# Value product of masked attention: one product of 128 keys, or two halves of 64 queries

## The edit

Each head's 128 queries are taken as two halves of 64. The three products over `v` become six of 256 columns: the first half of the queries takes the earlier block's values as before, the second half takes its own block's values instead. What is left to correct then lies in 64 keys for each half: for the first half its own keys 0 to 63, added; for the second the earlier block's keys 64 to 127, subtracted. So `vd` is multiplied by `side`, which is 1 in partitions 0 to 63 and -1 in 64 to 127, and the three corrections become three pairs of products that contract 64 partitions each, the first of a pair in partitions 0 to 63 and one PSUM bank, the second in partitions 64 to 127 and the bank beside it. The output, in two banks, is read with a rearranged pattern, and the mask of the probabilities is made by halves, two instructions in place of one.

```diff
 WINDOW = 128
+HALF = P // 2
 THETA = 10000.0
...
         ident = table(4)
-        own_keys_turned = table(6).unsqueeze(1).to_broadcast([P, GQ, P])
+        keys_turned = [table(6)[:, 0:HALF].unsqueeze(1).to_broadcast([P, GQ, HALF]),
+                       table(5)[:, HALF:P].unsqueeze(1).to_broadcast([P, GQ, HALF])]
         cT = sb("cT", [P, KT, B])
...
         vT = sb("vT", [P, S])
+        side = sb("side", [P, 1])
         probs = sb("probs", [P, GQ, P])
...
         p_s = ps("p_s", [P, GQ, 2 * P])
-        p_t = ps("p_t", [P, 2, 512])
-        p_o = ps("p_o", [P, 512])
+        p_to = ps("p_to", [P, 3, 512])
+        p_t, p_o = p_to[:, 0:2, :], p_to[:, 2, :]
+
+        p_oo = p_to[:, 1:3, 0:GQ * HALF]
         p_w = ps("p_w", [P, 512])
...
         swapped, sin_done, rope_sum = sem("swapped"), sem("sin_done"), sem("rope_sum")
+        side_ready = sem("side_ready")
         rope_hi, rope_done, v_hi = sem("rope_hi"), sem("rope_done"), sem("v_hi")
...
             return kT[half][:, :] if PROJ[i] == "K" else q2[parity][half][:, PIECE[PROJ[i]], :]
+
+        def queries(tile, a):
+
+            return tile.rearrange("p (h n) -> p h n", h=GQ)[:, :, a * HALF:(a + 1) * HALF]
+
+        def both(tile):
+
+            return tile.rearrange("p (h a n) -> p a h n", h=GQ, a=2)

...
                                     pe.wait_ge(v_lo_done, step(G, b) + 1)
-                                mm = pe.matmul(p_o[:, :], v[a][:, max(r - 1, 0), :], pT[w][:, 0, :],
-                                               start=(i == 0), stop=(r == 0 and i == 2))
+                                for part in range(2):
+                                    mm = pe.matmul(p_oo[:, part, :], v[a][:, max(r - 1 + part, 0) if r else 0, :],
+                                                   queries(pT[w][:, 0, :], part), start=(i == 0), stop=(r == 0 and i == 2))
                             if r == 1:
...
                                         pe.wait_ge(lo_placed, placed_at(G, b, r) + 1)
-                                    mm = pe.matmul(p_o[:, :], vd[a][:, r - 1, :], pT[w][:, 1, :], start=False, stop=(i == 2))
+                                    for part in range(2):
+                                        rows = slice(part * HALF, (part + 1) * HALF)
+                                        mm = pe.matmul(p_oo[:, part, :], vd[a][rows, r - 1, :],
+                                                       queries(pT[w][rows, 1, :], part), start=False, stop=(i == 2))
                             mm.then_inc(pv_done, 1)
...

+                    if isinstance(k, int) and k == 0:
+                        act.wait_ge(side_ready, 2)
                     act.wait_ge(maxed, k + 1)
...
                                 act.wait_ge(vd_ready, step(G, b) + 1)
-                                nc.scalar.copy(vd[0][:, :, :], v_diff[:, :, :]).then_inc(vd_hi, 1)
+                                nc.scalar.mul(vd[0][:, :, :], v_diff[:, :, :], side[:, 0:1]).then_inc(vd_hi, 1)
                             for i in blocks[r][0]:
...
                             act.wait_ge(pv_done, k + 1)
-                            nc.scalar.copy(oT[0][:, :], p_o[:, :]).then_inc(o_hi, 1)
+                            nc.scalar.copy(both(oT[0][:, :]), p_oo.rearrange("p a (h n) -> p a h n", h=GQ)).then_inc(o_hi, 1)
                             if r == 0 and b == 0:
...

+                nc.vector.memset(side[0:HALF, :], 1.0).then_inc(side_ready, 1)
+                nc.vector.memset(side[HALF:P, :], -1.0).then_inc(side_ready, 1)
                 dve.wait_ge(c_exped, 1)
...

+                    if isinstance(k, int) and k == 0:
+                        dve.wait_ge(side_ready, 2)
                     dve.wait_ge(scores_ready, k + 1)
...
                     for half, placed in zip(pT, (hi_placed, lo_placed)):
-                        nc.vector.tensor_tensor(half[:, 1, :].rearrange("p (h n) -> p h n", h=GQ),
-                                                half[:, 0, :].bitcast(F32).rearrange("p (h n) -> p h n", h=GQ),
-                                                own_keys_turned, ALU.mult).then_inc(placed, 1)
+                        for part in range(2):
+                            ins = nc.vector.tensor_tensor(queries(half[:, 1, :], part), queries(half[:, 0, :].bitcast(F32), part),
+                                                          keys_turned[part], ALU.mult)
+                        ins.then_inc(placed, 1)

...
                     dve.wait_ge(o_hi, k + 1)
-                    nc.vector.tensor_tensor(oT[1][:, :], p_o[:, :], oT[0][:, :].bitcast(F32), ALU.subtract).then_inc(o_done, 1)
+                    nc.vector.tensor_tensor(both(oT[1][:, :]), p_oo.rearrange("p a (h n) -> p a h n", h=GQ),
+                                            both(oT[0][:, :].bitcast(F32)), ALU.subtract).then_inc(o_done, 1)

...
                                 dve.wait_ge(vd_hi, step(G, b) + 1)
-                                nc.vector.tensor_tensor(vd[1][:, :, :], v_diff[:, :, :], vd[0][:, :, :].bitcast(F32),
-                                                        ALU.subtract).then_inc(vd_lo, 1)
+                                nc.vector.scalar_tensor_tensor(out=vd[1][:, :, :], in0=v_diff[:, :, :], scalar=side[:, 0:1],
+                                                               in1=vd[0][:, :, :].bitcast(F32), op0=ALU.mult,
+                                                               op1=ALU.subtract).then_inc(vd_lo, 1)
                             for i in tail(r, 0) if idle else []:
...
                         pool.sem_inc(pool_seen, 1)
-                        nc.gpsimd.affine_select(half[:, 1, :].rearrange("p (h n) -> p h n", h=GQ),
-                                                half[:, 0, :].bitcast(F32).rearrange("p (h n) -> p h n", h=GQ),
-                                                pattern=[[0, GQ], [1, P]], compare_op=ALU.is_ge, fill=0.0,
-                                                base=0, channel_multiplier=-1).then_inc(placed, 1)
+                        nc.gpsimd.affine_select(queries(half[:, 1, :], 0), queries(half[:, 0, :].bitcast(F32), 0),
+                                                pattern=[[0, GQ], [1, HALF]], compare_op=ALU.is_ge, fill=0.0,
+                                                base=0, channel_multiplier=-1)
+                        nc.gpsimd.affine_select(queries(half[:, 1, :], 1), queries(half[:, 0, :].bitcast(F32), 1),
+                                                pattern=[[0, GQ], [-1, HALF]], compare_op=ALU.is_ge, fill=0.0,
+                                                base=-(HALF + 1), channel_multiplier=1).then_inc(placed, 1)

```

## The computation

```python
h = layernorm(x) * (1 + ca) + sa
q, k, v = rope(h @ wq), rope(h @ wk), h @ wv      # 32 query heads, 8 key/value heads, 128 wide
scores = einsum('bqhgd,bshd->bhgqs', q, k) * 128 ** -0.5
allowed = (j <= i) & (j > i - 128)
attn = softmax(where(allowed, scores, neg))
out = einsum('bhgqs,bshd->bqhgd', attn, v) @ wo
x = x + ga * out
# then a second layer norm, the base layer and 8 low-rank experts (2 per row)
```

## Where the time went without the edit

| | before |
|---|---|
| time, median of 3 runs | 1548.01 us (1546.1 to 1548.27) |
| profiled execution | 1544.95 us, span 1543.2 us |
| TensorE products (PE) | 1459.2 us busy, 95%, 7376 instructions |
| weight loads (PEld) | 1200.9 us, 78% |
| VectorE (DVE) | 1082.3 us, 70% |
| ScalarE (ACT) | 794.4 us, 51% |
| GpSimd (POOL) | 818.1 us, 53% |
| chain that ended last | PE 69%, DVE 10%, issue 7%, POOL 6%, ACT 6% |
| granted TensorE clock, mean | 0.983 |

### Profiler output for the unedited kernel

The page is one execution under the profiler, slowest core; times in us unless marked ns, Lnnn a source line. Parts: engine busy times, 40 slices in busy tenths (PEclk is TensorE's granted clock), DMA queues, the critical chain, the costliest instruction groups (busy, mean ns, idle before and its releaser), DMA issues.

```text
span 1543.2 us, 23432 instructions
## 1 busy us (share of the span) xinstructions
PE 1459.2 (95%) x7376; PEld 1200.9 (78%) x7376; DVE 1082.3 (70%) x1786; ACT 794.4 (51%) x2109; POOL 818.1 (53%) x701
## 2 busy tenths in 40 slices
PE   5899999999999999998999999999999999986687
PEld 5488888888888888877788888888888888875565
DVE  6777667766776776777667767677766767777784
ACT  1355555555555555555555555555555555544231
POOL 2555455545455546456555555465554555457354
PEclk9999999999999999999999999999999999998799
DMA  9101010100101010101002010101010101110011
GB/s 354 53 28 42 27 41 27 41 27 27 41 0 48 20 41 27 41 28 41 28 1 66 3 41 27 41 27 41 27 41 27 41 27 41 55 62 1 0 55 55
DMA packets 48811, 64.09 MB, mean 42 GB/s; under 512 B 5756, under 2 KB 22268, under 8 KB 48776
## 3 DMA queue, kind: packets, MB, share of 16 engines
q1 hardware_dynamic: 48776, 63.67, 12.6%
HBM read 59.47 MB, written 4.19 MB: 41 GB/s over the span
## 4 chain that ended last, share of the span: by engine, by line
PE 69%; DVE 10%; issue 7%; POOL 6%; ACT 6%; DMA 1%; POOLq 0%; DVEq 0%; SPq 0%; ACTq 0%
PE ring L417 25%; PE p_w L545 18%; PE p_s L424 11%; PE p_o L524 4%; POOL kT_lo L1213 3%; PE p_o L533 3%; PE p_t L455 3%; POOL swap L1209 3%; ACT p_s L673 3%; DVE p_s L892 2%; DVE nmax L894 1%; ACT swap L660 1%; ACT swap L659 1%; PE ring L494 1%; DVE acc L862 1%
## 5 line engine op out<-in xcount | busy, mean ns | idle before, releaser
L417 PE MATMUL ring<-hT,wq_s_hi 128*128 128x512 f32 x1024 | 326.1, 395 | 4.4 <-DVE hT L954 3.2
L1209 POOL TENSOR_TENSOR swap<-swap,tab 128x512 f32<-128x512 f32 x129 | 167.7, 1300 | 269.3 <-ACT swap L660 269.1
L673 ACT ACTIVATE p_s<-p_s,nmax 128x128 f32<-128x128 f32 x512 | 174.5, 341 | 178.2 <-DVE nmax L894 178.2
L883 DVE TENSOR_TENSOR rot<-rot,swap 128x512 f32<-128x512 f32 x160 | 181.3, 1133 | 73.2 <-POOL swap L1209 67.9
L417 PEld LDWEIGHTS ring<-hT,wq_s_hi 128*128 128x128 f32 x1024 | 190.8, 191 | 41.1 <-DVE hT L954 3.6
L545 PE MATMUL p_w<-wo_s_hi,oT_hi 128*128 128x512 f32 x512 | 214.0, 418 | 3.1 <-DVE oT_lo L944 1.1
L545 PE MATMUL p_w<-wo_s_hi,oT_lo 128*128 128x512 f32 x512 | 202.3, 395 | 0.0
L417 PE MATMUL ring<-hT,wq_s_lo 128*128 128x512 f32 x512 | 201.9, 394 | 0.0
L545 PE MATMUL p_w<-wo_s_lo,oT_hi 128*128 128x512 f32 x512 | 201.2, 393 | 0.0
L664 ACT CAST q_hi<-rot 128x512 fp32r<-128x512 f32 x128 | 79.6, 622 | 196.0 <-DVE rot L883 195.2
L1227 POOL TENSOR_TENSOR wo_s_lo<-wo_in,wo_s_hi 128x512 fp32r<-128x512 f32 x64 | 81.4, 1292 | 169.6 <-ACT wo_s_hi L667 169.6
(11 more groups left out here) (215 smaller groups left out, 3351.6 us busy)
## 6 DMA issues: line engine op xcount, KB each, us to landing
wq_in<-in_L_attn_wq SPq DMA_DIRECT2D x16, 1024.0 KB, 5.6
wo_in<-in_L_attn_wo SPq DMA_DIRECT2D x16, 1024.0 KB, 5.3
wm<-in_L_wmod SPq DMA_DIRECT2D x6, 1024.0 KB, 13.6
acc<-in_L_attn_x SPq DMA_DIRECT2D x4, 1024.0 KB, 12.8
wk_in<-in_L_attn_wk SPq DMA_DIRECT2D x16, 256.0 KB, 5.9
wv_in<-in_L_attn_wv SPq DMA_DIRECT2D x16, 256.0 KB, 6.4
xr<-in_L_attn_x SPq DMA_DIRECT2D x4, 1024.0 KB, 6.6
out<-rot SPq DMA_DIRECT2D x8, 256.0 KB, 2.0
```

The lines of the kernel that those rows point to most:

```text
L417: mm = pe.matmul(dst[:, :], lhs, hT[b_next][rhs][:, k, :], start=(at == 0), stop=(at == MM - 1))
L673: nc.scalar.activation(p_s[:, h, 0:P], p_s[:, h, 0:P], ACT.Exp, bias=nmax[:, h:h + 1], accum_out=rsum[:, h:h + 1]).then_inc(exped, 1)
L883: nc.vector.tensor_tensor(rot[par][:, :], rot[par][:, :], swap[par][:, :], ALU.add).then_inc(rope_sum, 1)
L1209: nc.gpsimd.tensor_tensor(swap[par][:, :], swap[par][:, :], sin, ALU.mult).then_inc(sin_done, 1)
```

## Forecast, written ahead of the run

TensorE was taken to bound the attention loop. Of 24 us saved in 96 corrected blocks two thirds, 16 us, would arrive; less 4 us for the other products, 12 us remain: 1536 us, range 1520 to 1566 us.

## Measured

The edit hardly moved the run time (+0.35%).

| | before | after |
|---|---|---|
| time, median of 14 runs each | 1546.76 us (1541.97 to 1550.14) | 1551.46 us (1548.8 to 1555.1) |
| span of the profiled execution | 1543.2 us | 1547.5 us |

The change made the kernel slower: the ratio is 1.0035, 95% interval 1.0022 to 1.0049. The forecast was 1536 us.

A forecast was written before the change was run, and what follows sets the result against it.

The forecast's parts named there:

- the two passages between whole and split array: Around the three correction pairs of a block: passing into and out of the split array costs an estimated 0.07 us.
- the prediction's sum for a block: In a corrected block's value product: 0.32 us less for corrections, 0.07 us taken off for passing, so 0.25 us saved.
- the 4 us for the other products: First three value products made six full-height ones: +0.03 us a block, in 128 blocks +4 us.
- the two products of a pair stream together: In the corrections: three steps of 0.12 us stand where 0.68 us stood, 0.32 us less.
- six products of 256 columns for three of 512 cost 0.03 us: In each block's full-height value products: 6 x 0.12 against 3 x 0.23 us, +0.03 us.
- which blocks pay: Key's chain passes by one of three corrected blocks per step; two thirds of 24 us count, 16 us.
- GpSimd's masks in halves are off the path: Masking the probabilities on GpSimd: halves cost some tenths of a us, but masks were ready at 817.16, used at 820.43 us.
- The other side: In the corrections: weight loads don't overlap, nothing saved, 15 us lost in 96 blocks, about 1570 us; chance of slower 0.38.

## Afterwards

### Why the prediction was wrong

The forecast was 1536 us; measured were 1551.46 us against 1546.76 us before, a ratio of 1.0035 (1.0022 to 1.0049): slower where faster was forecast. The time lies inside the stated range of 1520 to 1566 us; the direction was wrong. A step of the kernel takes one key head and one sequence through four blocks of queries, and the last three have corrections.

- **Main cause: the two passages between whole and split array, mis-sized at 0.07 us.** The change wraps its three correction pairs, which use half of the array's rows each, between full-height products, so TensorE passes into the split array and out again in each of 96 blocks. The prediction sized both passages together as half of the 0.16 us by which a product outlasts its step. Going by the steps of 0.12 us on either side, the passage in costs 0.20 us (812.47 us, where the last full-height slot ends, to 812.67 us, when the first split weights are in) and the passage out 0.21 us (813.02 to 813.22 us), about 0.4 us for both. In the trace each is a gap of about 0.09 us and then a weight load of 0.11 us that no product hides. With the same twelve products in an order that passes three times each way, the kernel took 1625.24 us against 1545.48 us before, which puts one passage in and one out at 0.38 us. Put into the prediction's sum for a block, 0.4 us turns its 0.25 us saved into 0.08 us lost, about 8 us in 96 blocks and 12 us with the 4 us for the other products; 6.0 us were measured in 31 of the 32 steps, as not every block pays (below). The Trainium skill, "TensorEngine Tiling (Array Packing)", section Key Properties, says that changing the tiling mode drains TensorE; the trace agrees, and shows a hidden weight load lost besides.
- **Right: the two products of a pair stream together.** Three pairs take three steps of 0.12 us. With both products of each pair put into the same rows, which leaves out the right keys of the second half, the kernel took 1584.21 us against 1548.27 us before, 32.6 us more in 31 steps than with the change, 0.35 us a block, where the prediction had 0.32 us saved. So the sum in a block is about 0.35 us won, 0.4 us lost.
- **Nearly right: six products of 256 columns for three of 512 cost 0.03 us.** They take 0.71 us in the chain against 0.68 us. Six corrections of 256 columns at full height take 0.72 us where three of 512 took 0.68 us. A kernel with all twelve at full height, no split and no passage, took 1554.93 us against 1545.48 us before (1.0052, 1.0033 to 1.0072) and 8.4 us more in 31 steps than the kernel before. By these rows, 0.07 us in each of 93 corrected blocks and 0.03 us in 31 others, about 7.4 of the 8.4 us are accounted for. This is the second cost of the change: halving alone loses 8.4 us, and the split with its passages gives 2.4 of them back, leaving the 6.0 us measured in those steps. The prediction had both parts in its sum, the 0.03 us and three pairs set against 0.68 us. These 2.4 us rest on the traces; the intervals of the two ratios overlap.
- **Wrong in place: which blocks pay.** The prediction let two of three corrected blocks count and the middle one, past which the key's chain runs over other engines, drop out. In the trace the first two corrected blocks both lose (value product and projections up to the next transposes 4.00 us against 3.88 in the first, 3.54 us against 3.40 in the second). The second is no shadow: ScalarE waits for its projection before it gets to the key, 1.40 us against 1.25. The third, the last block of a step, wins 0.13 us (5.87 against 6.00 us), since there the output product had waited for the value product's result, and the passage out falls behind that result into the former wait. With 0.03 us of the block without corrections these rows make 0.12 + 0.14 - 0.13 + 0.03 = 0.16 us, of the 0.19 us by which a step is longer on average.
- **Right: GpSimd's masks in halves are off the path.** Put alone into the kernel before they gave 1546.25 us against 1545.48 us (0.9996, 0.9982 to 1.0011), with 40 us more of GpSimd's busy time.
- **The other side was named with the wrong mechanism.** The prediction's way to a slower kernel was that weight loads don't overlap and a whole tail is lost in each block, 1570 us. The two products of a pair and their loads do overlap. A loss does occur at each passage, together 0.4 us a block and so more than the 0.16 us of that way, but with the pairs' saving against it the kernel takes 1551 us.

What stays open: the last step and the expert layer were 1.7 us shorter after the change in the profiled executions (169.9 against 171.6 us). No run was made on that; over the traces of seven kernels this part lay between 169.7 and 173.4 us. That the passage out costs nothing in the last block is read from the timelines and not shown by a run of its own.

### What to carry to other kernels

With these products (float32r, 64 rows, 256 columns) splitting the array by rows gave twice the pace only while it stayed split: one passage in and one out cost about 0.4 us, as much as is won by three and a half pairs of 256 columns (0.12 us each), so three pairs between full-height products win nothing by themselves, and each further return to full height costs again. Count the rise in the number of products too: cutting 512 columns into twice 256 cost 0.03 to 0.04 us for every three products. If such a stretch must be short, the last block of a step suggests putting it where its end releases work that TensorE waits for, so that the passage out lies in that wait.

### What was not expected of the hardware

- With three corrections of the upper rows queued ahead of three of the lower, the first of each still started together (814.59 us), and the stretch took 0.56 us against 0.55 us in pairs. The Trainium skill, "TensorE: Matmul & The Clock Gate", Part 3, says that a load for other rows is pulled ahead, which agrees; it also says that products start strictly in program order, and here the fourth in the program started before the second (814.82 us). The measurement decides.
- A passage costs nearly the same in either direction, 0.20 us in and 0.21 us out, about half of it (0.11 us) the weight load that is otherwise hidden.
